# Cross-attention and expert layer on eight cores: a prologue with one bank of first keys, late second-half statistics and value weights in two groups

## The diff under test

- Pair 0's keys of both kinds (context, latent) are made in one PSUM bank, and copied out in two instructions an engine, not four; `t1k` is a copy of `t1` whose first column is zero, so column 0 needs no separate care.
- The second half's statistics, root and normalisation come after pair 0's queries; VectorE normalises three tiles, ScalarE six, GpSimd four.
- The maxima go by turned chunks (512, 512, 512, 322 columns) for all pairs; pair 0 takes chunk 1 first, then 0, 2, 3.
- Value weights are loaded and multiplied in two groups of four pairs; the first ahead of the maxima, in two free banks.
- ScalarE makes the high query weights of pairs 1 to 7 in two parts; GpSimd makes the low ones of pair 1 ahead of the loop and the others at loop step 2, and the low rows of groups 2 and 3 at steps 5 and 8.
- ScalarE writes `lat_t`. Idle products: 11, 4 and 2 early ones (9, 2, 4 and 2 before), and 2 on either side of the shift.

```diff
-MAXW = COLS // 4 // 2 * 2
-MAXR = -(-(SC - 3 * MAXW) // 2) * 2
+MAXR = -(-(COLS - 3 * 512) // 2) * 2
+FIRST_CHUNKS = (1, 0, 2, 3)
+WQ_PARTS = [slice(P, 2 * P), slice(2 * P, PAIRS * P)]
+LATE_ROWS = {5: 2, 8: 3}
-WARM_LATENTS, WARM_KEYS, WARM_ROWS, WARM_WEIGHED = 9, 2, 4, 2
+WARM_LATENTS, WARM_KEYS, WARM_ROWS, WARM_SHIFT = 11, 4, 2, 2
-ACT_ROWS = [range(LATS, LATS + 3), range(KT - 3, KT)]
-DVE_ROWS = [range(LATS + 3, LATS + FULL // 2), range(LATS + FULL // 2, KT - 3)]
+ACT_ROWS = [(2, 3), (10, 11), (12, 13)]
+DVE_ROWS = (4, 5, 6)
+POOL_ROWS = [(7,), (8, 9), (14,)]
+VALUE_STEPS = [("vw", 0, 0), ("vw", 0, 1), ("m1", 0), ("m1", 1), ("vw", 1, 0), ("vw", 1, 1), ("m1", 2), ("m1", 3),
+               ("m2", 0), ("m2", 1), ("m2", 2), ("m2", 3)]
...
+        def value_bank(step):
+            if step[0] == "vw":
+                return (o_ps[:, 1, :], score[:, SBANKS - 1, :])[step[2]] if step[1] == 0 else score[:, step[2], :]
+            return o_ps[:, 1 if step[0] == "m2" else (1, 0, 1, 0)[step[1]], :]
...
 GpSimd
+            def normalise(group):
+                for k in POOL_ROWS[group]:
+                    r = rows_of(k)
+                    ins = nc.gpsimd.tensor_scalar(rows_in[0:r, k, 1:D], rows_in[0:r, k, 1:D], mean[0:r, k:k + 1], rstd[0:r, k:k + 1],
+                                                  ALU.subtract, ALU.mult)
+                ins.then_inc(pool_rows, 1)
+
+            spread_of(0)
+            normalise(0)
...
+            spread_of(1)
+            normalise(1)
+            normalise(2)
...
+            queries_weight_low(0)
+            rows_low(0)
+            rows_low(1)
...
             for n in range(NT):
                 if n in LATE_LOWS:
                     continue
+                if n == 2:
+                    queries_weight_low(1)
+                if n in LATE_ROWS:
+                    rows_low(LATE_ROWS[n])
...
 ScalarE
+            keys_high(0, 0)
             act.wait_ge(rstd_done, 2)
             normalise(0)
             queries_high(0)
+            columns_high(0)
+            columns_high(1)
+            weighed_high(0)
+            value_weights_out(("vw", 0, 0))
+            value_weights_out(("vw", 0, 1))
+            columns_copy(0)
+            columns_copy(1)
             act.wait_ge(rstd_done, 3)
             normalise(1)
+            normalise(2)
+            value_weights_out(("m1", 0))
+            value_weights_out(("m1", 1))
+            columns_high(2)
+            columns_high(3)
+            value_weights_out(("vw", 1, 0))
+            value_weights_out(("vw", 1, 1))
+            columns_copy(2)
+            columns_copy(3)
+            queries_weight_high(0)
+            rows_high(0)
+            value_weights_out(("m1", 2))
+            rows_high(1)
+            rows_high(2)
+            rows_high(3)
+            value_weights_out(("m1", 3))
+            queries_weight_high(1)
...
 VectorE
+            spread_of(0)
+            dve.wait_ge(wq_high, 1)
+            nc.vector.tensor_tensor(twice(first_wq_lo), first_wq(), twice(first_wq_hi).bitcast(F32), ALU.subtract)
+            dve.wait_ge(lat_turned, 1)
+            nc.vector.tensor_tensor(lat_lo[:], lat_t[:], lat_hi[:].bitcast(F32), ALU.subtract).then_inc(lat_done, 1)
+            keys_low(0, 0)
             dve.wait_ge(rstd_done, 2)
-            normalise(0)
-            keys_low(0, 0)
-            keys_low(1, 0)
+            normalise()
             queries_low(0)
-            dve.wait_ge(rstd_done, 3)
-            normalise(1)
-            weighed_low(0)
+            spread_of(1)
             for _, _, j in FIRST_MAX:
                 maximum(0, j)
-                if j == 7:
-                    dve.wait_ge(wq_in, 16)
-                    nc.vector.tensor_copy(wq_hi[:, P:], wq_raw[:, P:]).then_inc(others_wq_high, 1)
+                if j == 0:
+                    weighed_low(0)
             maxima(0)
             shift(0)
...
 TensorE, maxima(p, j)
+                    if c == 0:
+                        mm(m[:, 0:SX], lhs(1), cols_hi[:, 0:SX], start=True, stop=True)
+                        return mm(m[:, SX:512], lhs(0), cols_hi[:, SX:512], start=True, stop=True)
+                    if c == 3:
+                        return mm(m[:, 0:MAXR], lhs(0), cols_hi[:, COLS - MAXR:COLS], start=True, stop=True)
+                    return mm(m[:, 0:512], lhs(0), cols_hi[:, columns(c)], start=True, stop=True)
...
 TensorE, the prologue
+            def first_maxima(lo, hi):
+                for j in range(lo, hi):
+                    if j % 4 == 0:
+                        pe.wait_ge(cols_high, max(FIRST_CHUNKS[0:j // 4 + 1]) + 1)
+                    maxima(0, j)
...
             turn_rows(0)
+            pe.wait_ge(dve_rows, 1)
+            pe.wait_ge(pool_rows, 1)
             turn_rows(1)
-            run_idle(WARM_WEIGHED)
             weigh(0, 0)
             weigh(0, 1)
...
+            value_pairs(0)
+            first_maxima(0, 1)
+            value_weights(("m1", 0))
+            first_maxima(1, 4)
+            value_weights(("m1", 1))
+            first_maxima(4, 6)
+            pe.wait_ge(act_rows, 2)
+            pe.wait_ge(pool_rows, 2)
+            turn_rows(2)
+            first_maxima(6, 7)
+            pe.wait_ge(act_rows, 3)
+            pe.wait_ge(pool_rows, 3)
+            pe.wait_ge(value_copied, VALUE_AT["m1", 1])
+            turn_rows(3)
+            first_maxima(7, 8)
+            value_pairs(1)
+            first_maxima(8, 11)
+            value_weights(("m1", 2))
+            first_maxima(11, 16)
+            value_weights(("m1", 3))
+            run_idle(score[:, SBANKS - 1, :], WARM_SHIFT)
             shift(0)
+            run_idle(score[:, SBANKS - 1, :], WARM_SHIFT)
```

More of the change, by code:

```diff
@@ L303, in build @@
         act_rows = sem("act_rows")
+        pool_rows = sem("pool_rows")
+        lat_turned = sem("lat_turned")
         lat_high = sem("lat_high")
@@ L386, in _ @@
             sp.wait_ge(rest_got, 32)
-            sp.dma_start(wv[:, :, :], a["wv"]).then_inc(value_in, 16)
-            sp.dma_start(wo_t[:, :, :], a["wo_t"]).then_inc(value_in, 16)
+            for g in range(2):
+                pairs = slice(4 * g, 4 * g + 4)
+                sp.dma_start(wv[:, pairs, :], a["wv"][:, pairs, :]).then_inc(value_in[g], 16)
+                sp.dma_start(wo_t[:, pairs, :], a["wo_t"][:, pairs, :]).then_inc(value_in[g], 16)
             sp.dma_start(wk_t[:, P:], a["wk_t"][:, P:]).then_inc(wk_in, 16)
@@ L442, in _, with spread_of @@
             chain(nc.gpsimd.tensor_tensor(lat_w[:], lat_w[:], w2, ALU.mult))
+            pool.wait_ge(var_done, 1)
+            nc.gpsimd.tensor_tensor(rstd[:, 0:LATS], token_var[:], minus_half[:, 0:LATS], ALU.pow).then_inc(rstd_done, 1)
             nc.gpsimd.tensor_scalar(q_affine[:, 0:1], lat_w[:], Q_SCALE, None, ALU.mult)
+            nc.gpsimd.tensor_scalar(q_affine[:, 1:2], lat_b[:], Q_SCALE, None, ALU.mult).then_inc(affine_done, 1)
             nc.gpsimd.tensor_tensor(less_bias[:], lat_b[:], bias1, ALU.subtract)
-            nc.gpsimd.tensor_scalar(q_affine[:, 1:2], lat_b[:], Q_SCALE, None, ALU.mult).then_inc(affine_done, 1)
             chain(nc.gpsimd.tensor_scalar(t2k[:], fold_base[:], lat_w[:], None, ALU.mult))
             nc.gpsimd.tensor_copy(t2k[:, 0:1], less_bias[:]).then_inc(t2k_done, 1)
-            for h, (lo, hi) in enumerate(CTX_HALVES):
+            pool.wait_ge(rows_ready, 1)
+            nc.gpsimd.tensor_copy(rows_in[:, 0:LATS, 1:D], normed2[:, :, 1:D]).then_inc(token_rows, 1)
+            def spread_of(h):
+                lo, hi = CTX_HALVES[h]
                 pool.wait_ge(var_done, 2 + h)
@@ L473, in _, with queries_weight_low, rows_low @@
                 nc.gpsimd.tensor_tensor(cols_lo[:, c], cols_in[:, c], cols_hi[:, c].bitcast(F32), ALU.subtract).then_inc(cols_split, 1)
-            for g, (lo, hi) in enumerate(GROUPS):
+            def queries_weight_low(part):
+                pool.wait_ge(others_wq_high, part + 1)
+                w = WQ_PARTS[part]
+                nc.gpsimd.tensor_tensor(wq_lo[:, w], wq_raw[:, w], wq_hi[:, w].bitcast(F32), ALU.subtract).then_inc(wq_split, 1)
+            def rows_low(g):
+                lo, hi = GROUPS[g]
                 pool.wait_ge(high_set, g + 1)
@@ L545, in take, with value_weights_out @@
                 ins.then_inc(signal or emptied[i], 1)
[L547 to L552, removed]
-                else:
-                    dst = (m1, m2)[j // VALUE_PARTS - 1][:, part, 0:D]
-                nc.scalar.activation(dst, value_bank(j).rearrange("p (t d) -> p t d", d=D), ACT.Copy).then_inc(value_copied, 1)
+            def value_weights_out(step):
+                act.wait_ge(value_multiplied, VALUE_AT[step])
+                if step[0] == "vw":
+                    dst = m_all[:].rearrange("p (g t o) d -> p g o t d", g=2, o=2)[:, step[1], step[2]]
+                else:
+                    part = slice(4 * step[1], 4 * step[1] + 4)
+                    dst = (m1 if step[0] == "m1" else m2)[:, part, 0:D]
```

(138 more changed lines are left out.)

69 lines of the change are left out of this document (22 added, 47 removed).

## The computation

```python
lat = layer_norm(x) * ln2_w + ln2_b
lat = lat * (1 + cond) + cond
kv_in = concatenate(layer_norm(ctx) * ln1_w + ln1_b, lat)        # 1857 rows
q = lat @ Wq.T
k, v = split(kv_in @ Wkv.T)                                     # 16 heads of 64
w = softmax(q k' / 8)                                           # over 1857 keys, per head
x = x + (w @ v) @ Wo.T
y = layer_norm(x)
x = x + moe(y) + shared(y)       # 16 experts, top 2 with sigmoid gates, width 128; shared width 256
```

## Baseline

| | |
|---|---|
| time, median of 3 (lowest, highest) | 303.45 us (302.12, 303.49) |
| profiled execution's own time; span of its slowest core | 303.64 us; 301.9 us |
| spans of the eight cores | 297.3 to 301.9 us |
| PE busy, granted clock of that core | 285.6 us (95%), 0.966 |
| DVE, ACT, POOL busy | 212.1, 199.5, 207.4 us |
| PE busy tenths, 40 slices | 6669899999999999999999999999999999997995 |
| PEclk, 40 slices | 9695799999999999999999999999999999999799 |
| DMA busy tenths, 40 slices | 6530530000000000000000000300000000000000 |

### One profiled run, no edit

One profiled execution on the slowest core, in us unless ns is written; L12 is line 12 of the kernel. 1 busy time (PEld: TensorE's weight loads), 2 busy tenths in 40 slices (PEclk: granted clock), 3 DMA queues, 4 the chain that ended last, 5 costly groups with the idle time before them and its releaser, 6 DMA issues.

```text
span 301.9 us, 4451 instructions; the slowest of 8 cores (297.3 to 301.9 us)
## 1 busy us (share of the span) xinstructions
PE 285.6 (95%) x1450; PEld 231.6 (77%) x1450; DVE 212.1 (70%) x423; ACT 199.5 (66%) x410; POOL 207.4 (69%) x217
## 2 busy tenths in 40 slices
PE   6669899999999999999999999999999999997995
PEld 4556487677887887788788878887888788676993
DVE  2974614977775878587858577675868799468782
ACT  3474489558558846994598469657955786664452
POOL 5538577446756966588679778956986998645463
PEclk9695799999999999999999999999999999999799
DMA  6530530000000000000000000300000000000000
GB/s 126 167 115 2 208 131 0 2 0 0 2 0 0 1 2 1 0 2 0 0 1 2 1 2 0 130 2 0 1 2 0 1 0 2 1 0 0 2 1 21
DMA packets 2406, 7.02 MB, mean 23 GB/s; under 512 B 525, under 2 KB 1230, under 8 KB 2254
## 3 DMA queue, kind: packets, MB, share of 16 engines
q1 hardware_dynamic: 1950, 6.60, 7.0%
q10 hardware_dynamic: 432, 0.13, 0.3%
HBM read 6.60 MB, written 0.13 MB: 22 GB/s over the span
## 4 chain that ended last, share of the span: by engine, by line
PE 84%; DVE 7%; ACT 4%; DMA 2%; issue 1%; POOL 1%; POOLq 0%; SPq 0%; DVEq 0%; ACTq 0%
PE score L1029 10%; PE score L1031 10%; PE score L1030 10%; PE o_ps L1029 9%; PE o_ps L1031 9%; PE o_ps L1030 9%; PE misc L1104 7%; PE misc L1166 2%; PE misc L1167 2%; DMA early<-in_ctx 2%; PE o_ps L1049 2%; PE misc L1105 1%; PE misc L1090 1%; DVE part_max L785 1%; PE misc L1091 1%
## 5 line engine op out<-in xcount | busy, mean ns | idle before, releaser
L500 POOL TENSOR_TENSOR p_lo<-p,p_hi 128x512 fp32r<-128x512 f32 (+1 forms) x118 | 155.0, 1323 | 56.2 <-ACT p_hi L582 47.6
L581 ACT ACTIVATE p<-score 128x512 f32<-128x512 f32 (+1 forms) x120 | 72.7, 606 | 62.7 <-PE score L1031 62.2
L785 DVE TENSOR_REDUCE part_max<-misc 128x1 f32<-128x464 f32 (+1 forms) x128 | 75.7, 632 | 20.9 <-PE misc L1104 19.0
L582 ACT ACTIVATE p_hi<-score 128x512 fp32r<-128x512 f32 (+1 forms) x120 | 72.3, 603 | 0.0
L1029 PE MATMUL score<-g_hi,keys_split 128*128 128x512 f32 (+1 forms) x120 | 47.7, 397 | 1.0 <-DVE g_hi L796 1.0
L1029 PE MATMUL o_ps<-p_hi,keys_split 128*128 128x512 f32 (+1 forms) x120 | 48.6, 405 | 0.0
L1031 PE MATMUL o_ps<-p_lo,keys_split 128*128 128x512 f32 (+1 forms) x120 | 47.4, 395 | 0.0
L1031 PE MATMUL score<-g_lo,keys_split 128*128 128x512 f32 (+1 forms) x120 | 47.3, 394 | 0.0
L1030 PE MATMUL o_ps<-p_hi,keys_split 128*128 128x512 f32 (+1 forms) x120 | 47.2, 393 | 0.0
L1030 PE MATMUL score<-g_hi,keys_split 128*128 128x512 f32 (+1 forms) x120 | 47.2, 393 | 0.0
L1104 PE MATMUL misc<-keys_split,g_hi 128*128 128x464 f32 x96 | 35.0, 421 | 1.0 <-issue 0.7
(11 more groups left out here) (210 smaller groups left out, 516.7 us busy)
## 6 DMA issues: line engine op xcount, KB each, us to landing
early<-in_units SPq DMA_DIRECT2D x2, 960.0 KB, 4.8
early<-in_units SPq DMA_DIRECT2D x1, 1536.0 KB, 7.4
early<-in_ctx SPq DMA_DIRECT2D x2, 384.0 KB, 6.1
early<-in_wv SPq DMA_DIRECT2D x1, 512.0 KB, 4.8
early<-in_wo_t SPq DMA_DIRECT2D x1, 512.0 KB, 7.4
early<-in_wk_t SPq DMA_DIRECT2D x1, 448.0 KB, 8.1
early<-in_wq_t SPq DMA_DIRECT2D x1, 448.0 KB, 8.7
x_in<-in_x SPq DMA_DIRECT2D x1, 128.0 KB, 2.8
```

Of the source, the lines that this page charges most:

```text
L500: nc.gpsimd.tensor_tensor(p_lo[0:k, n % RP, :], p32[0:k, n % R32, :], p_hi[0:k, n % RP, :].bitcast(F32), ALU.subtract).then_inc(lows_done, 1)
L581: nc.scalar.activation(p32[0:k, n % R32, :], score[0:k, n % SBANKS, :], ACT.Exp)
L582: nc.scalar.activation(p_hi[0:k, n % RP, :], score[0:k, n % SBANKS, :], ACT.Exp).then_inc(exps_done, 1)
L785: nc.vector.tensor_reduce(part_max[:, b, c:c + 1], misc[:, i, 0:width], AX.X, ALU.max).then_inc(emptied[i], 1)
```

## Forecast, written ahead of the run

The main loop keeps TensorE 95% busy, so the gain is how much earlier its first scores start, less work pushed into the loop: 303.45 - 7 + 1.5 = 297.9 us, range 294.8 to 301.3.

## Timing with the edit

New time over old: 0.9884, so faster.

The changed kernel took 299.34 us (median; 298.71 to 299.52) beside 302.78 us for the kernel before, now the median of four (the three above and one of 301.30 us): a ratio of 0.9884, 95% interval 0.985 to 0.9919, so 1.2% faster. The profiled execution has core spans of 294.2 to 297.6 us (297.3 to 301.9 before) and clocks of 0.988 to 0.994 (0.966 to 0.986).

The account below looks back on a forecast made before the run.

Parts of the forecast that it names:

- The first maximum: Prologue: with the second half's statistics and root moved behind the first half, it starts near 15 us, 3 us gained.
- The stretch of sixteen maxima: Prologue, from first maximum to last of pair 0: VectorE ends near 27 us, TensorE near 31 us; taken as 29 us.
- VectorE's side: Pair 0's maxima: 9.3 us for sixteen plus 1.3 us for low parts and late statistics, alone ending near 27 us.
- TensorE's side: Same stretch: 16 us before at 0.50 of its clock; if that clock returns, it ends near 31 us.
- First scores: Start of the main loop's first score product: near 31 us instead of 38.00 us, 7 us earlier.
- The 2 us for the shift: Between the end of pair 0's maxima, taken as 29 us, and the first scores near 31 us: 2 us.
- Given back: Loop's first steps: GpSimd's late low weights and rows, about 3.7 us, compete with its low products; 1.5 us charged.
- Later pairs' chunks of 512, 512, 512 and 322 columns: Main loop, later pairs' maxima: same columns in all, only cut differently; nothing charged.
- The other side: TensorE at half clock from 15 us, GpSimd's late work on the path, uneven chunks costing later pairs: about 305 us; slower 0.04.
- its second part: Part of the slower case, in the loop's first steps: GpSimd's late work of 3.7 us lands wholly on the path.

## Afterwards

### Why the direction and the range were right, and the two terms were not

**The main cause.** The kernel is 3.4 us faster because the first scores start 8.0 us earlier on the mean of the cores (28.39 us for 36.43), and because 4.4 of these are lost again in pair 0's stretch of the loop (32.71 us for 28.29). The gain is 2.5 us at the first maximum, and 5.5 us from there to the end of pair 0's maxima. The loss is one VectorE operation, the first step of the latent shift, held for 3.29 us while GpSimd worked off a backlog, and the half clock that TensorE got after waiting for it. With GpSimd's late query weights and its last group of rows moved to later steps the stretch took 28.28 us and the kernel 294.98 us; with GpSimd left alone and that VectorE step moved behind four maxima, 28.28 us and 295.08 us.

**The first maximum, forecast 3 us earlier by taking the second half's statistics off the chain: right in kind, 2.5 us in size.** Putting the statistics alone back cost 2.1 us at the first maximum, 2.1 us at the first scores and brought the kernel to 301.83 us. The other 0.4 us were not isolated.

**The stretch of sixteen maxima, forecast to end between VectorE's 27 us and TensorE's 31 us, taken as 29 us: the term was too long.** The end was at 27.69 us on the profiled core, with the clock at full speed (1.00, 2.4 GHz) from start to end on every core; the stretch took 11.83 us in the mean for 17.34. VectorE's side, 12 us (27 less 15), was right in size, though the late statistics were done ahead of the first maximum and not in the stretch. TensorE's side was not: its 31 us is 15 us and the 16 us that this stretch was put at for half clock, so the forecast let the clock come back and still added the time without it. Nor was the stretch 16 us long before the change: the profiled core took 18.3 us (18.08 to 36.40 us). What the clock is worth is 2.7 us: with the old order of work, three cores that happened to keep full clock took 14.65 us. With TensorE's wait ahead of the value products filled in the kernel before, the scores started 2.1 us earlier and the kernel took 300.29 us, with full clock on six of eight cores and about 0.35 us spent on the idle products. The 2.8 us that are left (14.65 less 11.83) are the new order of value products and maxima, with the wait for the raw copies gone; how much each of these gives stays open, as does which part of the change brought the clock back.

**First scores, forecast at 31 us, 7 us earlier: measured 29.31 us on the profiled core, 8.0 us earlier in the mean.** The 2 us for the shift were 1.6.

**Given back, forecast as 1.5 us out of GpSimd's 3.7 us of late work, by low products that come late: the step that failed.** The amount was 4.4 us, and the way was another. The low products came late by 0.18 us once, on TensorE's third value product. GpSimd's lateness did its harm on VectorE, which the sum did not look at: a 0.7 us operation there waited until GpSimd had caught up, the maxima stood behind it, TensorE had no bank and idled 3.1 us, and came back at a clock of 0.61 to 1.00, by core. About 2.8 us of the 4.4 are the wait and the rest is that clock.

**Later pairs' chunks of 512, 512, 512 and 322 columns, charged nothing: right.** With the held operation out of the way pair 0's stretch is 28.28 us with these chunks and 28.29 with the old ones, and behind it the loop kept its length (234.4 and 234.5 us).

**The other side (half clock, GpSimd's late work wholly on the path, dear chunks: 305 us)** came true in size in its second part alone, and by another way: 4.4 us were given back, more than the whole late work's 3.7 us, but the prologue had gained more than that. The sum of 297.9 us was 1.4 us low: 1.0 us too little gained, 2.9 us too little given back, and a kernel before whose median became 302.78 us for 303.45 when a fourth execution was added. The first two errors have opposite signs, so the total came nearer than the term that failed; that much was luck.

The page "SBUF — State Buffer" of the Trainium skill says, in "SBUF: two separate sides", that VectorE with two SBUF inputs and a GpSimd operation that reads SBUF need the same port, that one of them locks it for a whole instruction, and that the other "fully blocks". The operations held here have two SBUF inputs, and the maxima from PSUM ran beside the same GpSimd work at 0.6 us each, which agrees. That the wait ran over six GpSimd instructions, 6.63 us, is this case's measurement and goes beyond one instruction.

### What to carry to other kernels

When work is moved into a loop onto an engine with slack, look at what its neighbour does in those steps, not at its own products alone: a small VectorE operation with two SBUF operands should not stand ahead of critical work while GpSimd is behind. Either spread GpSimd's extra work over steps with gaps or put the operation behind the critical one; both gave back 4.4 us here. Filling a wait with idle products can restore the clock, but measure what that is worth: here 2.1 of the 8 us, and 2.7 us on cores that kept full clock without them.

### What the runs showed of the hardware

- GpSimd and VectorE (two SBUF operands) exclude each other, either way. In pair 1 of the changed kernel the first step met one running GpSimd operation and took 1.23 us, up to 0.54 us behind that operation's end; the second step started together with GpSimd's next one and took 0.68 us, and GpSimd's took 1.84 us for 1.29:

```profile
66.34 1.23 DVE L880 TENSOR_TENSOR shifted<-g_hi 1x512 f32<-1x512 f32 x1
...
67.81 0.68 DVE L882 TENSOR_TENSOR shifted<-shifted,g_lo 1x512 f32<-1x512 f32 x1
```

```profile
65.74 1.29 POOL L534 TENSOR_TENSOR p_lo<-p,p_hi 128x512 fp32r<-128x512 f32 x1 [1.29 <-ACT p_hi L619]
67.81 1.84 POOL L534 TENSOR_TENSOR p_lo<-p,p_hi 128x512 fp32r<-128x512 f32 x1 [0.78 <-ACT p_hi L619]
```

- VectorE operations with one input in PSUM and one in SBUF were not held: two of them (`g_lo` from `misc` and `g_hi`) took 1.29 us together beside GpSimd's unbroken work.
- With GpSimd's next instructions ready for over 1 us, VectorE was passed over at every change of instruction until the backlog ended: 3.29 us over three of them, 6.63 us over six, the same on all eight cores. With the next one ready for about 0.3 us it got in at the first change. Where between the two it turns, and whether age or depth of the backlog decides, was not measured.
- After 3.1 us of idle time TensorE's granted clock over the next 7 us was between 0.61 and 1.00, by core (below 1.00 a mean of full and half clock, 2.4 and 1.2 GHz), and pair 0's stretch 31.06 to 33.88 us.
